# Taking the unread products of ones out of the score units of the first three batches

## What was changed

The nine products of ones ahead of score units 2, 6 and 10 in the first three batches are no longer issued. The six at the start and the four in the rounds of the choice stay. The order of everything else, its waits and its banks are as they were.

```diff
-WARM_UNITS = (2, 6, 10)
...
                     p, t = divmod(unit, NT)
                     pe.wait_ge(A["stack"], HP * b + p + 1)
-                    if b < CHOICES[0][1] and unit in WARM_UNITS:
-                        keep_warm(score_banks(n))
                     for j in range(2):
```

## The computation

```
qkv = (x @ qkv_w + qkv_b).reshape(B, N, 3, H, dk)        # 32, 375, 3, 8, 16
q, k, v = (jnp.moveaxis(qkv, (2, 3), (0, 2))[i] for i in range(3))
scores = jnp.einsum('bhnd,bhmd->bhnm', q, k) * scale
M = jnp.max(scores, axis=-1) - jnp.mean(scores, axis=-1)
_, top_idx = jax.lax.top_k(M, n_top)                      # 93 of 375 rows
row_sel = jnp.zeros((B, H, N), bool).at[bidx, hidx, top_idx].set(True)
attn = jax.nn.softmax(jnp.where(row_sel[..., None], scores, -1000000000.0), axis=-1)
out = jnp.einsum('bhnm,bhmd->bhnd', attn, v)
...
# output projection, layer norm, FFN with gelu, layer norm,
# convolution, max pool, elu, layer norm; a second attention; top-2 of 8 experts
```

## Where the time went without the edit

| | before |
|---|---|
| device time, median of 3 runs | 303.25 us (302.34 to 303.5) |
| span of the profiled execution, slowest core | 299.9 us |
| spans of the eight cores | 294.2 to 299.9 us |
| TensorE busy | 270.0 us (90%) |
| VectorE busy | 169.4 us (56%) |
| ScalarE busy | 161.5 us (54%) |
| chain that ended last, share of TensorE | 76% |

### One profiled run, no edit

One profiled execution on the slowest core, in us unless ns is written; L12 is line 12 of the kernel. 1 busy time (PEld: TensorE's weight loads), 2 busy tenths in 40 slices (PEclk: granted clock), 3 DMA queues, 4 the chain that ended last, 5 costly groups with the idle time before them and its releaser, 6 DMA issues.

```text
span 299.9 us, 4211 instructions; the slowest of 8 cores (294.2 to 299.9 us)
## 1 busy us (share of the span) xinstructions
PE 270.0 (90%) x1456; PEld 183.0 (61%) x1456; DVE 169.4 (56%) x500; ACT 161.5 (54%) x349; POOL 28.0 (9%) x55
## 2 busy tenths in 40 slices
PE   7699999884299997899999899999999999999992
PEld 4354454542154442453464458888879989998991
DVE  1255454787995789858473744674736622541321
ACT  2642334344029585569579585857546565554550
POOL 7050010100000010210011201120100000000000
PEclk9955557795579999989999999999999999999998
DMA  4558900000000000000000004000130050003200
GB/s 106 130 148 293 262 9 0 0 4 0 0 0 0 2 0 2 0 0 3 0 0 2 1 0 88 19 0 2 9 108 3 2 105 13 0 2 35 82 2 13
DMA packets 9819, 10.84 MB, mean 36 GB/s; under 512 B 2068, under 2 KB 6408, under 8 KB 9800
## 3 DMA queue, kind: packets, MB, share of 16 engines
q1 hardware_dynamic: 9800, 10.59, 14.0%
HBM read 10.18 MB, written 0.41 MB: 35 GB/s over the span
## 4 chain that ended last, share of the span: by engine, by line
PE 76%; DVE 11%; ACT 10%; issue 2%; POOL 0%; ACTq 0%; POOLq 0%
PE ps L710 14%; PE ps L724 14%; PE ps L429 6%; PE ps L498 5%; ACT ex L809 4%; PE ps L559 4%; PE ps L609 4%; PE ps L613 4%; PE ps L542 3%; DVE maxes L1009 3%; PE ps L476 3%; PE ps L630 3%; DVE choose_work L1025 2%; DVE top_v L1021 2%; PE ps L451 2%
## 5 line engine op out<-in xcount | busy, mean ns | idle before, releaser
L1009 DVE TENSOR_REDUCE maxes<-ps 125x2 f32<-125x750 f32 x48 | 43.7, 936 | 32.4 <-PE ps L498 32.3
L913 ACT ACTIVATE moe_hidden<-ps,mb 128x188 f32<-128x188 f32 x128 | 45.6, 414 | 27.3 <-PE ps L710 27.0
L710 PE MATMUL ps<-h2nT,mw 128*128 128x188 f32 x256 | 51.5, 325 | 0.0
L724 PE MATMUL ps<-moe_hidden,mw 128*128 128x188 f32 x256 | 50.6, 323 | 0.0
L724 PEld LDWEIGHTS ps<-moe_hidden,mw 128*128 128x128 f32 x256 | 42.2, 190 | 1.3
L809 ACT ACTIVATE ex<-ps 125x750 f32<-125x750 f32 x48 | 36.2, 795 | 12.1 <-PE ps L542 11.5
L710 PEld LDWEIGHTS ps<-h2nT,mw 128*128 128x128 f32 x256 | 41.9, 190 | 0.5 <-issue 0.2
L429 PE MATMUL ps<-ones_f 128*128 128x376 f32 x38 | 22.7, 719 | 11.6 <-DVE choose_work L1025 9.4
L959 POOL TENSOR_TENSOR rstd<-veps,mhalf 94x2 f32<-94x2 f32 (+1 forms) x20 | 15.1, 756 | 183.4 <-DVE veps L1052 183.4
L1218 DVE TENSOR_TENSOR gated<-ps,gate_bc 128x188 f32<-128x188 f32 x28 | 9.9, 353 | 26.9 <-PE ps L724 26.8
L559 PE MATMUL ps<-ex,v 125*32 125x375 f32 x192 | 20.2, 494 | 0.0
(11 more groups left out here) (179 smaller groups left out, 394.7 us busy)
## 6 DMA issues: line engine op xcount, KB each, us to landing
mw<-in_W SPq DMA_DIRECT2D x1, 2048.0 KB
gate_bc<-gate_scratch SPq DMA_DIRECT2D x4, 376.0 KB, 6.0
gate_bc<-gate_scratch SPq DMA_DIRECT2D x4, 282.0 KB, 5.5
x<-in_x SPq DMA_DIRECT2D x4, 187.5 KB
w<-in_ffn_w SPq DMA_DIRECT2D x2, 256.0 KB, 4.8
mask_rows_loaded<-in_consts SPq DMA_DIRECT2D x1, 384.0 KB, 6.1
gate_bc<-gate_scratch SPq DMA_DIRECT2D x4, 94.0 KB, 4.7
out<-h SPq DMA_DIRECT2D x4, 94.0 KB
```

The lines of the kernel that those rows point to most:

```text
L710: last = mm(ps[:, ring_bank(done), NB * k:NB * k + NB], mw1[:, e, 128 * f:128 * f + 128], h2nT[b][:], start=True, stop=True)
L724: last = mm(ps[:, output_bank(b, e), 0:NB], mw2[:, e, f, :], mh[e % 2][:, f, :], start=(f == 0), stop=(f == NF - 1))
L913: fn(mh[e % 2][:, f, :], ps[:, ring_bank(2 * done + half), NB * k:NB * k + NB], ACT.Relu, bias=mb1[:, NF * e + f:NF * e + f + 1]).then_inc ...
L1009: vv.tensor_reduce(maxes[0:TP, t, b, 2 * p:2 * p + 2], ps[0:TP, bank:bank + 2, 0:N], AX.X, ALU.max).then_inc(A["maxed"], 1)
```

## Forecast, written ahead of the run

TensorE was taken to bound the score stage: 11.8 us of products less 2 us of waits leave 9.8 us, less 6 us for the clock some 3.8 us, giving 299.4 us, range 294.5 to 305.0 us.

## Measured

Change in run time: -0.72%.

| | before | after |
|---|---|---|
| device time, median of 4 runs | 303.38 us (302.34 to 303.61) | 301.6 us (299.88 to 301.64) |
| ratio | | 0.9928, 95% interval 0.9899 to 0.9958 |
| span of the profiled execution, slowest core | 299.9 us | 299.4 us |
| spans of the eight cores | 294.2 to 299.9 us | 292.8 to 299.4 us |
| start of the choice, median of the cores (range) | 68.1 us (62.0 to 70.5) | 65.6 us (62.9 to 67.1) |

A forecast was written before the change was run, and what follows sets the result against it.

The forecast's parts named there:

- the waits for VectorE: Score stage: with the products of ones gone, waits for the maxima of two units before take their place, estimated 2 us.
- TensorE bounds the stage, and its end starts everything behind: Up to about 70 us: waits run mostly through TensorE, and the stage's end starts the choice of rows.
- 9.8 us at an unchanged clock: Score stage: about 11.8 us of removed products less 2 us of exposed waits leave about 9.8 us.
- 11.8 us of products: Chain's first 105 us: products of ones take 17.3 us; without the opening 5.49 us, about 11.8 us belong to the nine.
- 6 us lost by a later return of the clock: Score stage: without full-height ones, some cores return later to 2.4 GHz; about half of 12 us, 6 us, is lost.
- an estimate of 12 us: Remaining products, mainly 47 to 70 us: if the clock stayed at half through the stage, 12 us more.
- the slower case of the prediction: Scores: the clock never comes back, all 12 us are lost, exposed VectorE waits stay; time ends near 305 us.
- The 3.8 us: Whole kernel: expected gain of some 3.8 us, 9.8 us less 6 us for the clock.
- The gain of the stage passes through to the end: Behind the choice of rows: everything waits for the choice, so the stage's gain was counted in full, without a further term.
- The rival, that waits for VectorE ate the gain: Score stage, posed for the experiments: VectorE's reductions set the pace once the ones are gone; no chance given.
- Half of the clock loss, as the slowest of eight counts: Score stage: the slowest of eight cores counts, so about half of the 12 us clock loss, 6 us, was taken.

## Looking back

### Why the prediction was right in direction and too high in size

It forecast 3.8 us less, and the kernel became 2.2 us faster (ratio 0.9928, interval 0.9899 to 0.9958). One step failed, that the gain of the score stage reaches the end; one term, the waits for VectorE, was half of what it measured.

**The main cause.** The nine unread products gave most of their own cost back, by TensorE's clock and by covering waits for VectorE. On the chain of waits up to the choice of rows (medians of the cores) they took 11.3 us. Without them the other products of TensorE on the chain take 4.0 us more (36.5 to 40.4 us), since the time at full clock in the stage falls from 24.0 to 7.2 us, and VectorE's reductions take 4.4 us more (6.54 to 10.98 us). What is left at the start of the choice is 2.5 us (68.1 to 65.6 us; medians do not add up exactly). That the clock loss comes from the ones is shown by running them at 32 rows in place of 128, so that they take the same time: the choice then started at 76.2 us, against 68.1 us with full products, 8.1 us later, and the kernel took 313.2 in place of 304.3 us.

**TensorE bounds the stage, and its end starts everything behind: held.** The products of ones were on the chain, and without them it ends earlier.

**9.8 us at an unchanged clock: too high, by the waits.** The step took 11.8 us of products and 2 us of newly exposed waits for VectorE. The products were right (11.8 us on the slowest core, 11.3 us in the median). The waits were too small by half, 4.4 us in place of 2 us, on the slowest core as in the median. By the chain the step is 11.3 - 4.4 = 6.9 us in the median, and 7.4 us on the slowest core.

**6 us lost by a later return of the clock: right mechanism, and the size was a guess.** It had been half of an estimate of 12 us. On the chain the other products grew by 4.0 us in the median. This is not the whole of what the clock is worth, as the chain passes fewer products where it now passes waits; with all products in place and only the clock lower (the ones at 32 rows) the loss was 8.1 us. The granted clock from 15 to 60 us fell from a median of 0.70 to 0.55. It still came back, on seven cores for 3 to 4 us between 42 and 48 us and again between 59 and 65 us, after the two full-height projections of a batch; so the slower case of the prediction, with no return at all and 305 us, did not come about. The Trainium skill, "TensorE: Matmul & The Clock Gate", section "Part 1: The HAM clock gate", says that the default is the slow clock and that activity releases it. The runs agree that activity counts, as nine products of 128 rows in place of 32 gave a clock of 0.70 in place of 0.54; where that section names the state of busy as the fast one, the measurement decides: with products of 32 rows TensorE was busy for 43.35 of 45 us at a clock of 0.50.

**The 3.8 us: close for the stage by luck.** Of the two terms taken from the 11.8 us of products, the waits were 2.4 us too small and the clock, by the chain, 2.0 us too large, so that the errors nearly cancel. The stage gained 2.5 us in the median and 3.4 us on the slowest core.

**The gain of the stage passes through to the end: failed.** The prediction had no term for what lies behind the choice. From there to the end the median core took 230.8 us before and 232.3 us after. This part goes by the time that a core spends at half clock between about 98 and 148 us: 227.8 us for cores with none of it, about 229.4 us with 3.4 us, 230.8 us with 6.8 us and 232.3 us with 10.2 us. After the change five of eight cores had two such stretches between 110 and 130 us, one had a single long one, and two had none; before all had between 3 and 10 us of it. From eight cores on either side it is not shown that the change itself makes these stretches more frequent; with short reductions and no ones none of eight cores had one, with short reductions and the ones three of eight. It is shown where the time went in this pair of executions: the slowest core reached the choice 3.4 us earlier (70.5 to 67.1 us) and lost 2.9 us behind it (229.4 to 232.3 us). By the times of four runs each 2.2 us are left.

**The rival, that waits for VectorE ate the gain: a part.** The reductions on the chain grew by 4.4 us, as much as the other products did. With the reductions cut to half their columns and no ones, the waits on the chain fall by 7.8 us and the choice starts at 61.6 us in place of 65.6 us, 4.0 us earlier, as ScalarE's work and TensorE's come in their place. The two causes are not apart, though. With the ones in place the same cut moves the start by 10.3 us (68.1 to 57.8 us), while only 3.9 us of waits leave the chain: on seven of eight cores the clock then holds at full.

**Half of the clock loss, as the slowest of eight counts:** the prediction took half for that reason, a guess. In the profiled pair the start of the choice spread over 8.5 us before and over 4.2 us after, and the slowest core gained 3.4 us in it where the median gained 2.5 us.

### What to carry to other kernels

Products that nobody reads are priced by two runs: the change that removes them, and one in which they take the same time with fewer rows. Here their activity was worth 8.1 us, and leaving out the inactive ones gained 10.6 us, of which up to 3.7 us were clock. When a product before a wait is removed, add the exposed waits and the clock lost in them, not the waits alone. On many cores read the median and the slowest core of each stage apart: with short reductions the full ones started the choice 4 us earlier in the median, and the kernel still took 300.2 to 302.1 us in four of five runs, against 293.7 us without them, as one core or more missed the return of the clock. In the fifth run none missed it and the two kernels took the same.

### What the runs showed of the hardware

- TensorE can be busy for 43.35 of 45 us and stay at 1.2 GHz (a granted clock of 0.50, core 0 with the ones at 32 rows). Over the cores the same order had a median clock of 0.54 with nine products of 32 rows and of 0.70 with nine of 128.
- Executions of one program differ from core to core in where the clock returns: before, the start of the choice ranged from 62.0 to 70.5 us. The spans behind the choice fall into steps: 227.8, about 229.4, 230.8, 232.3 and 234.3 us, with 0 and about 3.4, 6.8, 10.2 and 16 to 17 us at half clock between 98 and 148 us.
- Of two cores with the same program and a start of the choice only 2.1 us apart, one kept 1.00 from 110 to 120 us and one got 0.66, with TensorE busy for 8.78 and 8.14 us of it. What decides this wasn't tried.
